# Counts of far edges placed between the halves of the last nine expert steps

**Profiler page.** The page is one execution under the profiler, slowest core; times in us unless marked ns, Lnnn a source line. Parts: engine busy times, 40 slices in busy tenths (PEclk is TensorE's granted clock), DMA queues, the critical chain, the costliest instruction groups (busy, mean ns, idle before and its releaser), DMA issues. The chain is left out here.

```text
span 1078.4 us, 15875 instructions
## 1 busy us (share of the span) xinstructions
PE 753.9 (70%) x4636; PEld 626.1 (58%) x4636; DVE 851.2 (79%) x2684; ACT 454.1 (42%) x1146; POOL 641.0 (59%) x595
## 2 busy tenths in 40 slices
PE   0103788889999969959999999999994303534323
PEld 0102666778888858748888888888883202221123
DVE  7998678858888869996999910788887598988388
ACT  1007778866666546525555555000001303336223
POOL 2003334447777760277777777888888777777400
PEclk9999889989999969989999999655555555566656
DMA  7001011112232112212222211000000202344401
GB/s 248 8 15 28 27 33 47 48 41 62 60 61 59 19 11 43 81 30 87 69 68 87 79 38 10 7 7 7 7 6 9 48 8 68 96 140 111 113 19 40
DMA packets 72795, 55.14 MB, mean 51 GB/s; under 512 B 32535, under 2 KB 65434, under 8 KB 72733
## 3 DMA queue, kind: packets, MB, share of 16 engines
q1 hardware_dynamic: 56204, 48.72, 14.3%
q0 software_dynamic: 16384, 5.54, 6.2%
q10 hardware_dynamic: 144, 0.20, 0.0%
HBM read 36.65 MB, written 17.76 MB: 50 GB/s over the span
## 5 line engine op out<-in xcount | busy, mean ns | idle before, releaser
L592 POOL DMA_INDIRECT sb_arena<-table,sb_arena x384 | 446.3, 1162 | 163.4 <-issue 116.7
L576 POOL DMA_INDIRECT sb_late<-lists,sb_window_at x128 | 128.3, 1003 | 51.2 <-issue 42.0
L773 PE MATMUL ps_four<-sb_late 128*128 128x64 bf16 x1064 | 136.4, 301 | 4.7 <-DVE sb_late L1435 0.7
L1433 DVE TENSOR_TENSOR sb_late<-sb_far_lo,sb_iota_lo 128x1792 bf16<-128x1792 bf16 x76 | 83.0, 1092 | 68.8 <-PE ps_four L773 65.6
L773 PEld LDWEIGHTS ps_four<-sb_late 128*128 128x128 bf16 x1064 | 122.4, 143 | 18.5 <-DVE sb_late L1435 14.6
L746 PE MATMUL ps_four<-sb_we,sb_arena 128*128 128x128 f32 x1024 | 131.3, 281 | 0.0
L746 PEld LDWEIGHTS ps_four<-sb_we,sb_arena 128*128 128x128 f32 x1024 | 119.1, 191 | 14.6 <-issue 14.6
L738 PE MATMUL ps_H<-sb_x2nT,sb_we 128*128 (+1 forms) x512 | 124.2, 387 | 0.9 <-DVE sb_be_parts L1226 0.9
L980 ACT ACTIVATE sb_arena<-ps_H,sb_be_c 128x256 f32<-128x256 f32 x256 | 106.7, 471 | 31.7 <-PE ps_H L738 29.9
L554 POOL TENSOR_TENSOR sb_root<-sb_var,sb_nhalf 128x6 f32<-128x6 f32 x15 | 20.2, 1346 | 153.6 <-DVE sb_var L1297 85.6
L738 PEld LDWEIGHTS ps_H<-sb_x2nT,sb_we 128*128 128x128 f32 x512 | 94.8, 195 | 11.8 <-DVE sb_be_parts L1226 1.0
(11 more groups left out here) (283 smaller groups left out, 1427.7 us busy)
## 6 DMA issues: line engine op xcount, KB each, us to landing
outputs<-sb_arena SPq DMA_DIRECT2D x24, 512.0 KB
sb_arena<-outputs SPq DMA_DIRECT2D x12, 1024.0 KB, 6.4
sb_arena<-in_adj SPq DMA_DIRECT2D x32, 256.0 KB, 2.9
sb_arena<-table,sb_arena POOLq DMA_INDIRECT x384, 2.8
sb_x2nT<-in_L_ffn_edge_index SPq DMA_DIRECT2D x8, 512.0 KB, 7.6
sb_xs<-in_x SPq DMA_DIRECT2D x32, 128.0 KB, 2.7
out_x<-sb_xs SPq DMA_DIRECT2D x12, 256.0 KB, 2.6
sb_late<-lists,sb_window_at POOLq DMA_INDIRECT x128
```

The costliest lines, as they stand in the source:

```text
L576: pool.indirect_dma_start(bk.bitcast(i32)[:, p * WINDOW:(p + 1) * WINDOW], None, lists, bass.IndirectOffsetOnAxis(ap=window_at[:, p:p + 1] ...
L592: pool.indirect_dma_start(rows[:, g, c, o, :], None, table[0:M, :], bass.IndirectOffsetOnAxis(ap=idxT[:, at:at + 1], axis=0), bounds_check ...
L773: last = nc.tensor.matmul(ps_F, hot_lo[k][:, :, c], hot_hi[k][:, :, c], start=(first and c == 0), stop=(end and c == FB - 1))
L1433: V.tensor_tensor(hot_lo[k], far_lo[:, bass.ds(b * FB, FB)].unsqueeze(1).to_broadcast([P, P, FB]), iota_lo[:, :, :], ALU.is_equal)
```

**Starting point.**

- Time, median of three: 1079.8 us
- The profiled execution's own time: 1080.15 us
- Its span: 1078.4 us
- TensorE matmul busy: 753.9 us (70%)
- VectorE busy: 851.2 us (79%)
- ScalarE busy: 454.1 us (42%)
- GpSimd busy: 641.0 us (59%)
- Granted TensorE clock, mean of the span: 0.812

**Computes.**

```python
x = x + gnn(layernorm(x), adj, ...)                 # 32 graphs, 256 nodes, 128 features
# _forward of the second layer, cut to what matters:
h = (x_flat @ W_gat).reshape(M, HEADS, NUM_EXPERTS)
src = concatenate([edge_index[0], arange(M)]); dst = concatenate([edge_index[1], arange(M)])
e = leaky_relu(a_src[src] + a_dst[dst], 0.2)
ee = exp(e - segment_max(e, dst)[dst])
alpha = ee / (segment_sum(ee, dst)[dst] + 1e-16)
agg = segment_sum(h[src] * alpha[:, :, None], dst).reshape(M, 16) + b_gat
scores = layernorm(agg, ln_gamma, ln_beta).reshape(M, HEADS, NUM_EXPERTS).mean(1)
w = softmax(top_k(scores, 2))
for ei in range(4):
    g = where(topk_i == ei, w, 0.0).sum(-1)
    hh = gelu(x @ W1[ei] + b1[ei])
    out = out + g[..., None] * (hh @ W2[ei] + b2[ei])
```

**Change tried.** In TensorE's program 72 of the 76 blocks of counts move into steps 24 to 32 of the experts: four blocks ahead of each half. The last four stay behind the experts. These nine steps and the last four blocks are written out instead of looped. The matmuls, their operands, and the other engines' programs stay the same.

```diff
--- before.py
+++ after.py
@@ -347,7 +347,9 @@
         out_b = outputs.rearrange("(b g p) c -> b p g c", g=BLOCK, p=P)
         tab_t = table[0:M, :].rearrange("(g u q) c -> g q u c", u=2, q=P)
 
-        IDX_AFTER = ((1, 3, 0), (3, 4, 1), (4, 6, 2), (6, GROUPS // 2, None))
+        MIXED = GROUPS - 8
+        MIXED_BLOCKS = 4
+        IDX_AFTER = ((1, 3, 0), (3, 4, 1), (4, 6, 2), (6, MIXED // 2, None))
         FIRST, END = -2, GRAPHS + 5
         COUNTED_BEFORE, COUNT_STEPS = 16, 14
         COUNT_PIECES = 4
@@ -728,9 +730,18 @@
 
             obank = [bank_T[:, :], bank_A[:, :]]
 
-            def experts(g, p, outs):
+            def counts(b, k, first, end):
+                pe.wait_ge(s["hot_built"], b + 1)
+                for c in range(FB):
+                    last = nc.tensor.matmul(ps_F, hot_lo[k][:, :, c], hot_hi[k][:, :, c],
+                                            start=(first and c == 0), stop=(end and c == FB - 1))
+                last.then_inc(s["hot_used"], 1)
+
+            def experts(g, p, outs, mixed=()):
                 more = not isinstance(g, int) or g < GROUPS
                 for k in range(PAIR):
+                    for b in mixed[k * MIXED_BLOCKS:(k + 1) * MIXED_BLOCKS]:
+                        counts(b, b % 2, b == 0, b == FARCOLS // FB - 1)
                     if more:
                         for e in (2 * k, 2 * k + 1):
                             some(pe, s["hh_ready"], 4 * g + e - 3, None)
@@ -765,22 +776,11 @@
                     experts(2 * j + 1, 1, True)
                 if c is not None:
                     chunk_idx(c)
-            experts(GROUPS, 0, True)
-
-            def counts(b, k, first, end):
-                pe.wait_ge(s["hot_built"], b + 1)
-                for c in range(FB):
-                    last = nc.tensor.matmul(ps_F, hot_lo[k][:, :, c], hot_hi[k][:, :, c],
-                                            start=(first and c == 0), stop=(end and c == FB - 1))
-                last.then_inc(s["hot_used"], 1)
-
-            counts(0, 0, True, False)
-            counts(1, 1, False, False)
-            with pe.Fori(1, FARCOLS // FB // 2 - 1) as j:
-                counts(2 * j, 0, False, False)
-                counts(2 * j + 1, 1, False, False)
-            counts(FARCOLS // FB - 2, 0, False, False)
-            counts(FARCOLS // FB - 1, 1, False, True)
+            for g in range(MIXED, GROUPS + 1):
+                first = (g - MIXED) * PAIR * MIXED_BLOCKS
+                experts(g, g % 2, True, range(first, first + PAIR * MIXED_BLOCKS))
+            for b in range((GROUPS + 1 - MIXED) * PAIR * MIXED_BLOCKS, FARCOLS // FB):
+                counts(b, b % 2, b == 0, b == FARCOLS // FB - 1)
             pe.wait_ge(s["eo_used"], TILES)
             pe.wait_ge(s["far_added"], 1)
```

**Predicted.** TensorE's path through experts and counts was taken to bound the change, decided by the clock: counts end 47 us later, 13 absorbed, so 1079.8 + 34 = 1114, or 1108 us with some halves at full clock; range 1077 to 1138.

**Effect.** Run time went up by 4.1%.

The kernel with the change takes 1125.6 us (median of four runs, 1124.30 to 1126.37), before it takes 1080.4 us on the same chip. The ratio is 1.041, with a 95% interval of 1.040 to 1.043: slower by 45 us.

What follows compares the result with a forecast made beforehand.

Steps and rivals of the forecast that it cites:

- The main cause: In steps mixing counts and experts, each counts stretch was to bring the clock to 0.50 and each expert half to 6.2 us.
- The idle stretch: Ahead of step 24, TensorE was to stand idle from 605.8 to 623.2, 17.4 us, until the first hot block was ready.
- What the mixing should give back: VectorE builds two blocks ahead in each half; at full clock a count block takes 1.45 us, four 6.3 us.
- The strongest way to the other side: Clock stays at 1.00, counts are done at 813, gathers still set the end, time 1078 us; chance of same 0.22, faster 0.05.
- The sum: Counts' end on TensorE: 623 + 211 + 22 + 7 = 863, 47 us after the 816 of before.
- The slack: In the last part, ScalarE's wait of 12.95 us for gathered rows was to absorb 13 of the 47 us delay.
- some halves at the full clock: Some of the mixed steps' expert halves were to run at full clock, lowering the estimate from 1114 to 1108 us.

**Why the prediction was right.**

**The main cause.** The change slows the kernel because TensorE's granted clock falls during each stretch of counts and is still low when the experts resume. The prediction said this: each stretch would bring the clock down to 0.50, and each expert half behind it would take 6.2 us instead of 4.03. In the kernel with the change the 16 full halves (two experts' first product and one tile's second) take 6.57 us on average, and the two short ones of the last step, which have no first product, 4.1 instead of 2.3: 40.6 + 3.6 = 44.2 us more on TensorE's path, of 56.7 us by which the counts are out later. In one such cycle the granted clock is 0.50 from 643.6 until 650.4, and the experts run from 645.2 to 651.75. When five further matmuls behind each block filled the counts' stretches, the clock stayed at 0.99 and the same halves went back to 4.03 us. VectorE's work beside them is not the cause: before, a half beside two hot blocks (the operands that VectorE builds for a block of counts) took 4.03 us at 1.00. When the same 72 blocks stood in 9 stretches instead of 18, the loss of the full halves fell from 40.6 to 12.7 us and the time to 1098.3 us.

The Trainium skill, in "TensorE: Matmul & The Clock Gate" under "HAM oscillation — how this bites in real kernels", describes a kernel in which each tile starts cold after a wait, so that the clock's transition is paid once per tile instead of once, and advises to restructure so that the array stays busy. The trace agrees that the loss is paid once per stretch. It differs in what comes before the fall: not a long wait, but counts from 638.2 to 643.6 that are 97% busy in the records (5.25 of 5.40 us), with no idle gap longer than 0.16 us, and the clock falls at their end.

**The idle stretch.** The prediction had TensorE idle for 17.4 us ahead of step 24, as the first hot block isn't ready; 17.07 us were measured. With this wait alone, and all counts behind the experts, the counts ended 19.7 us late (835.67 against 815.99) and the kernel took 1090.6 us, against 1080.7 before. With almost no wait (0.92 us), the mix beginning at step 26 and 56 blocks mixed instead of 72, it took 1099.4 us. Each of the two slows the kernel by itself.

**What the mixing should give back.** The prediction let TensorE gain from blocks that VectorE builds ahead during the experts, and estimated 1.45 us for a block of counts at the full clock and 6.3 us for four. This term was mis-sized, and no run shows 1.45 us. A row that was at hand showed this: in the kernel before, the window from 674.8 to 680 has 42 of these matmuls in 5.03 us at a clock of 1.00, which is 1.68 us for the 14 of a block. In the kernel with the filled counts a block took 1.68 us at 1.00 and 1.69 us at 0.50. Four blocks take about 7.1 us in the kernel with the change; the prediction's sum for the low clock already had 7.0. Before, with TensorE in step with VectorE, a block took about 1.86 us (141.1 us for 76). So TensorE's own pace on these matmuls is near the 1.72 us in which VectorE builds a block, and hardly depends on the clock; a block built ahead saves little. All the counts together became only 6.2 us shorter (134.9 us).

**The strongest way to the other side.** It was said that at a clock of 1.00 throughout the counts would be done at 813 and the kernel would take 1078 us. The condition didn't come about, and its sum was too low by the same term. An estimate from measured times, with 7.07 us of counts, halves of 4.03 and 2.3 and mixing from 624.6, is 624.6 + 16 x 11.1 + 2 x 9.4 + 7.3 = 828. The kernel with the filled counts, which ran at 0.99, gives a second estimate: its counts took 276.6 us from the first block (621.08) until they were out (897.66), 199 us without 72 x 1.08 us of filling, which from 624.6 is 823. Both lie behind the 816 of before, so by these estimates the change would have had nothing to gain even at the full clock.

**The sum.** Counts' end, after minus before:

| term | us |
|---|---|
| idle ahead of step 24 | 17.1 |
| slower expert halves | 44.2 |
| shorter counts | -6.2 |
| step 24 reached later (607.4 against 605.8) | 1.6 |
| sum | 56.7 |
| measured (872.73 - 815.99) | 56.7 |

The prediction had 47. It missed 6 us on the halves (16 x 0.37), 1 us on the counts of the 16 cycles (16 x 0.07), 1.6 us on the start of the first block (624.6 against 623), and the rest in the short halves and the last blocks.

**The slack.** ScalarE's wait of 12.95 us for gathered rows was to absorb as much of the delay. It absorbed 11.2 us (56.7 at the counts' end, 45.5 at the span's end); four kernels with other delays (the wait alone, the mix from step 26, eight blocks ahead of each step, the filled counts) gave nearly the same: 19.7 to 8.7 us, 30.1 to 18.8, 29.6 to 18.1 and 81.7 to 69.9, so 11.0 to 11.8. A wait at one place bounds what a delay loses there, but the last part takes 67.1 us behind its rows when they are there in time (1056.78 to 1123.9) and 65.1 us behind the wait (1013.32 to 1078.4). Before, VectorE had finished the sums of the part before (L1697, the last at 1004.16) during the wait and took up the new rows 2.31 us behind ScalarE (L1566, 1015.63); after, the last of these sums began at 1060.95 and the new rows came 4.78 us behind ScalarE (1061.56).

**The number.** The measured 1125.6 us lie 17.6 us above the forecast of 1108, within a range of 1077 to 1138 that is wide enough to hold an unchanged time too. Of the 17.6 us (17.5 by these terms), 9.7 are the counts' end, 1.8 the slack (11.2 instead of 13), and 6 were taken off for some halves at the full clock; none of the 16 halves came near 4.03 us (6.45 to 6.59). So the direction and the mechanism were right and the estimate of what a block built ahead saves was not; every miss of the sum made the measured time longer than forecast.

**What to carry to other kernels.**

Before light matmuls are put between heavy ones to fill a waiting engine, read the granted clock a few microseconds into a stretch of the light ones alone: if it falls there, each return to the heavy work pays again, and few long stretches are cheaper than many short ones (here 12.7 us in 8 stretches against 40.6 in 16). The light work's own pace at both levels of the clock, beside the pace of the engine that feeds it, shows whether there is anything to gain at all. And where an in-order engine is given work that depends on another engine, compare the time when it reaches that work with the time when the input is ready.

**What the runs showed of the hardware.**

- The granted clock can fall in a stretch in which TensorE is 97% busy in the records. The counts (128x64 bf16, new weights for each) began at 638.16 at 1.00 and were at 0.50 from 643.6.
- The level that suited the work least: it was high for most of the counts, which take the same for 28 matmuls at either level (before: 3.53 us at 674.85 with 1.00, 3.56 us at 682.26 with 0.50), and low for most of the experts, whose first product takes 1.89 us at 1.00 and 3.69 us at 0.50.
- Two stretches of seven microseconds, one light and one heavy, locked into a stable cycle of 13.6 us (651.75, 665.37, 679.00). With stretches of 14.5 us of counts the half behind them shortened from step to step, from 6.33 to 5.35 us. Five bf16 matmuls of 504 columns behind each block of counts held the clock at 0.99. What sets where in a stretch the clock moves was not tried.
